# A recurrent scan over half the key channels at a time, with a new order of the products around it

## The edit

A unit is now half of the key channels (2 tiles) of two value columns: again 400 elements, in 16 units, first the 8 of the first half, then the 8 of the second. `Z`, the start state and the decays (two banks) are laid out to match. Values, keys and receptance are projected and kept by halves, the decay mix comes first, the receptance mix and most projections go between the spreads, the gate's mix comes after unit 11. The rounding of `fWr` and its rest come after the products of the scan, two fillers before the centering and most fillers behind it are gone, and the gated bias products stand behind the `collect`s and the variance.

```diff
-        Z = place(RS, KT, T)
+        Z = place(2 * RS, KT // 2, T)
...
-        LERP_ORDER, XF_ORDER = (VAL, W, KEY, REC, GATE), (VAL, W, KEY)
-        PROJ_BANK = {VAL: 1, KEY: 2, REC: 0, GATE: 4}
+        LERP_ORDER, XF_ORDER = (W, VAL, KEY, REC, GATE), (W, VAL, KEY)
+        PROJ_BANK = {VAL: (2, 3), KEY: (4, 3), REC: (0, 1), GATE: (0, 0)}
         VB_BANKS = [5, 6, 2]
-        W_BANK = 7
+        W_BANKS = (7, 4)
...
+            def spread(n):
+                h, t = n // UNITS, 2 * (n % UNITS)
...
+                if n >= len(VB_BANKS):
+                    pe.wait_ge(a_done, n - len(VB_BANKS) + 1)
+                for i in range(2):
+                    for part in (1, 0):
+                        mm = pe.matmul(PS[:, VB_BANKS[n % len(VB_BANKS)], i * (N // 2):(i + 1) * (N // 2)], pick[:, t + i, :],
+                                       flat(v2[part][:, 2 * h:2 * h + 2, :]), start=(part == 1), stop=(part == 0))
+                mm.then_inc(vb_full, 1)
+            def collect(n):
+                h = n // UNITS
...
+                for t in (2 * (n % UNITS), 2 * (n % UNITS) + 1):
+                    j, i = t % VQ, t // VQ
+                    pe.matmul(PS[j * DH:(j + 1) * DH, Y_BANK, h * (N // 2):(h + 1) * (N // 2)], gather[:, i, :],
+                              flat(Z[:, h * RS + t, :, :]), start=(i == 0), stop=(i == RS // VQ - 1)).then_inc(y_full, 1)
...
             mix_first(0)
-            mix_first(1)
-            for f in LERP_ORDER[:4]:
+            keep_warm(2, 3, ident)
+            for f in LERP_ORDER[:3]:
                 mix_product(f)
...
+            project(VAL, "Wv", (0, 1), v_tiles)
...
+            project(KEY, "Wk", (0, 1), k_tiles)
             spread(0)
             spread(1)
-            project(REC, "Wr", (0, 1))
+            mix_first(1)
             spread(2)
-            project(REC, "Wr", (2,))
+            mix_product(REC)
             spread(3)
-            project(REC, "Wr", (3,))
+            project(VAL, "Wv", (2,), v_tiles)
             spread(4)
+            project(VAL, "Wv", (3,), v_tiles)
+            spread(5)
+            project(REC, "Wr", (0,), r_tiles)
+            spread(6)
+            project(REC, "Wr", (1,), r_tiles)
+            spread(7)
+            pe.wait_ge(v_kept, 2)
+            project(KEY, "Wk", (2, 3), k_tiles)
+            spread(8)
+            pe.wait_ge(lerp_done, LERP_ORDER.index(REC) + 1)
+            project(REC, "Wr", (2,), r_tiles)
+            spread(9)
+            project(REC, "Wr", (3,), r_tiles)
+            spread(10)
+            pe.wait_ge(r_kept, 1)
             mix_product(GATE)
...
+            spread(11)
             collect(0)
             collect(1)
+            pe.wait_ge(rk_done, 1)
+            pe.matmul(PS[:, RK_BANK, 0:N], const("rk_sum"), flat(rk), start=True, stop=True).then_inc(rk_full, 1)
+            spread(12)
             collect(2)
             collect(3)
             pe.wait_ge(lerp_done, GATE + 1)
+            project(GATE, "Wg", (0,), g_tiles)
+            spread(13)
+            project(GATE, "Wg", (1,), g_tiles)
+            spread(14)
+            project(GATE, "Wg", (2,), g_tiles)
             spread(15)
-            collect(4)
-            for t in range(5, 9):
-                collect(t)
+            project(GATE, "Wg", (3,), g_tiles)
+            for n in range(4, 2 * UNITS):
+                collect(n)
             project_gate_bias(0)
-            project_gate_bias(1)
-            for t in range(9, RS):
-                collect(t)
-                if t == 10:
-                    project_gate_bias(2)
-            keep_warm(2, 7, ident)
...
             outer(0)
+            for n in range(2 * UNITS):
+                if n + 1 < 2 * UNITS:
+                    outer(n + 1)
+                scan(n)
+                if n == 2:
+                    interpolate(REC)
+                if n == 6:
+                    split_values(1)
+                if n == 10:
+                    dve.wait_ge(ku_done, KT)
+                    dve.wait_ge(r_kept, 2)
+                    dve.tensor_tensor(rk, r32, rk, ALU.mult).then_inc(rk_done, 1)
+                if n == 11:
                     interpolate(GATE)
...
             mix(REC)
+            for n in BY_POOL:
+                if n == UNITS + 1:
+                    mix(GATE)
+                if n % UNITS == 0:
+                    pool.wait_ge(r_kept, n // UNITS + 1)
+                pool.wait_ge(scan_done, n + 1)
+                pool.tensor_tensor(pair_of(n).rearrange("p i m t -> p i (m t)"), pair_of(n).rearrange("p i m t -> p i (m t)"),
+                                   twice(half_of(r32, n)), ALU.mult).then_inc(p_pool, 1)
             for k in range(KT):
                 pool.wait_ge(fw_hi, k + 1)
```

More of the change, by code:

```diff
@@ L23 @@
 VQ = 4
+UNITS = RS // 2
 MIX = 32
@@ L244, in tiles, with pair_of, half_of, twice @@
             return v.rearrange("p (m t) -> p m t", t=T)
+        def pair_of(n):
+            return Z[:, 2 * n:2 * n + 2]
+        def half_of(v, n):
+            h = n // UNITS * (KT // 2)
+            return v[:, h:h + KT // 2]
+        def twice(v):
+            return v.rearrange("p (o m) t -> p o (m t)", o=1).to_broadcast([P, 2, N // 2])
         def bank(b):
@@ L262, in xattn_rwkv_kernel @@
         RES_BANKS = (6, 2, 7, 5)
-        MIX1_BANK, DEC1_BANK, DEC2_BANK = 0, 7, 0
-        MIXF_BANKS = [2, 3, 4, 5, 1]
-        LERP_ORDER, XF_ORDER = (VAL, W, KEY, REC, GATE), (VAL, W, KEY)
-        PROJ_BANK = {VAL: 1, KEY: 2, REC: 0, GATE: 4}
+        MIX1_BANK, DEC1_BANK, DEC2_BANK = 0, 0, 6
+        MIXF_BANKS = [4, 1, 3, 1, 0]
+        LERP_ORDER, XF_ORDER = (W, VAL, KEY, REC, GATE), (W, VAL, KEY)
+        PROJ_BANK = {VAL: (2, 3), KEY: (4, 3), REC: (0, 1), GATE: (0, 0)}
         VB_BANKS = [5, 6, 2]
-        W_BANK = 7
+        W_BANKS = (7, 4)
         Y_BANK, RK_BANK, CENTER_BANKS, GNVAR_BANK, GNSTD_BANKS = 3, 1, (2, 6), 7, (5, 1)
         WO_BANKS, FK_BANKS, FR_BANK, FV_BANKS = (4, 0), (0, 1, 3, 4), 2, 5
-        BY_VECTOR = [RS - 1]
-        BY_POOL = [t for t in range(RS) if t not in BY_VECTOR]
+        BY_VECTOR = [2 * UNITS - 1]
+        BY_POOL = [n for n in range(2 * UNITS) if n not in BY_VECTOR]
         def sem(name):
@@ L314, in xattn_rwkv_kernel @@
             "dec1_full", "decay_tanh", "dec2_full", "decay_exp", "decay_done")
-        proj_full = sem("projections_full")
+        v_tiles, k_tiles, r_tiles, g_tiles = sems("value_tiles", "key_tiles", "receptance_tiles", "gate_tiles")
         v_kept, v_hi, v_lo, k_kept, r_kept, pick_done = sems(
@@ L577, in mix_first @@
                         pe.wait_ge(xxx_done, 2 * (k + 1))
-                    mm = pe.matmul(PS[0:width, MIX1_BANK + part, 0:T], mix_w1[:, k, at:at + width],
+                    mm = pe.matmul(PS[0:width, MIX1_BANK, 0:T], mix_w1[:, k, at:at + width],
                                    xxx[:, k, :], start=(k == 0), stop=(k == KT - 1))
@@ L582, in mix_product @@
             def mix_product(f):
-                if f == 0:
+                if f == LERP_ORDER[0]:
                     pe.wait_ge(l1_in["mix_w2"], 16)
@@ L587, in mix_product @@
                     pe.wait_ge(mixing_set, 3)
-                if f == GATE:
-                    pe.wait_ge(v_kept, 1)
                 pe.wait_ge(mix_tanh, 1 + f // 3)
@@ L595, in mix_product, with project @@
                 mm.then_inc(mixf_full, 1)
-            def project(f, name, tiles=range(KT)):
+            def project(f, name, tiles, done):
                 if 0 in tiles:
@@ L604, in project @@
                         pe.wait_ge(xf_done, XF_ORDER.index(f) + 1)
-                    if f == REC:
-                        pe.wait_ge(dec_exp, KT)
                 for m in tiles:
                     for k in range(KT):
-                        mm = pe.matmul(PS[:, PROJ_BANK[f], m * T:(m + 1) * T], l1_w[name][:, k, m * P:(m + 1) * P],
+                        mm = pe.matmul(PS[:, PROJ_BANK[f][m // 2], m * T:(m + 1) * T], l1_w[name][:, k, m * P:(m + 1) * P],
                                        xf[f][:, k, :], start=(k == 0), stop=(k == KT - 1))
-                    mm.then_inc(proj_full, 1)
+                    mm.then_inc(done, 1)
@@ new lines, in spread @@
+            def spread(n):
+                h, t = n // UNITS, 2 * (n % UNITS)
+                if n == 0:
+                    pe.wait_ge(pick_done, VQ)
+                    pe.wait_ge(v_lo, 1)
+                if n == 1:
+                    pe.wait_ge(dec_exp, KT)
+                if n == UNITS:
+                    pe.wait_ge(v_lo, 2)
+                if n >= len(VB_BANKS):
[5 more added lines that the diff above has]
+                mm.then_inc(vb_full, 1)
@@ new lines, in collect @@
+            def collect(n):
+                h = n // UNITS
+                if n == 0:
+                    pe.wait_ge(k_kept, 2)
+                    pe.wait_ge(ku_done, KT)
+                if n in BY_VECTOR:
+                    pe.wait_ge(p_dve, BY_VECTOR.index(n) + 1)
+                else:
```

(138 more changed lines are left out.)

## What the kernel has to compute

```python
sx = shift(xa) - xa
m = tanh((xa + sx * maa_x) @ maa_w1) @ maa_w2      # five mixes: w, k, v, r, g
xw, xk, xv, xr, xg = (xa + sx * (maa_j + m_j) for each j)
w = exp(-exp(time_decay + tanh(xw @ decay_w1) @ decay_w2))
r, k, v = xr @ Wr.T, xk @ Wk.T, xv @ Wv.T
g = silu(xg @ Wg.T)
def step(s, inp):                                  # s is 16 x 16 for each head
    a = k_l[..., :, None] * v_l[..., None, :]
    out = einsum('bhs,bhst->bht', r_l, faaaa * a + s)
    return a + w_l[..., None] * s, out
y = scan(step, s0, (k, v, w, r))
y = group_norm(y) * gn_w + gn_b
x = x + (y * g) @ Wo.T
# then a channel mix: sigmoid(xr2 @ fWr.T) * (relu(xk2 @ fWk.T) ** 2 @ fWv.T)
```

## Baseline

| | |
|---|---|
| time, median of 3 runs | 154.69 us (154.57 to 155.3) |
| profiled execution's own time | 154.84 us |
| span in the profile, slowest core | 153.0 us (cores: 151.2 to 153.0) |
| PE busy | 144.9 us, 95% |
| DVE busy | 99.5 us, 65% |
| ACT busy | 76.7 us, 50% |
| POOL busy | 31.7 us, 21% |
| granted TensorE clock, mean | 0.998 on the slowest core |

### One profiled run, no edit

How to read it: one execution, slowest core, us unless ns; L and a number is a source line. 1 busy time by engine, 2 the same in 40 slices (tenths; PEclk the granted TensorE clock), 3 DMA queues, 4 the chain that set the end, 5 groups by cost and what they waited for, 6 DMA issues and landing times.

```text
span 153.0 us, 2760 instructions; the slowest of 8 cores (151.2 to 153.0 us)
## 1 busy us (share of the span) xinstructions
PE 144.9 (95%) x1047; PEld 117.5 (77%) x1047; DVE 99.5 (65%) x245; ACT 76.7 (50%) x194; POOL 31.7 (21%) x54
## 2 busy tenths in 40 slices
PE   7999999999998999999999799999899999999991
PEld 5288888687776789898877699999469356888890
DVE  0684674788595275966765664558999993357712
ACT  3331453785584478977765983171300942019510
POOL 2000000000038000000002004900998778000000
PEclk9999999999999999999999999999999999999999
DMA  5999999999985289999999400000000000000001
GB/s 144 247 311 307 347 336 345 340 328 241 271 292 248 113 298 326 327 317 321 325 347 334 143 2 4 0 2 0 0 4 0 0 0 0 4 0 0 0 0 54
DMA packets 4886, 25.57 MB, mean 167 GB/s; under 512 B 660, under 2 KB 989, under 8 KB 2442
## 3 DMA queue, kind: packets, MB, share of 16 engines
q1 hardware_dynamic: 4870, 25.40, 51.5%
q10 hardware_dynamic: 4, 0.00, 0.0%
HBM read 25.20 MB, written 0.20 MB: 166 GB/s over the span
## 4 chain that ended last, share of the span: by engine, by line
PE 79%; DVE 7%; ACT 4%; POOL 4%; DMA 2%; issue 1%; ACTq 0%; DVEq 0%
PE PS L610 10%; PE PS L553 9%; PE PS L387 8%; PE PS L367 6%; PE PS L368 6%; PE PS L369 6%; POOL arena L1285 3%; PE PS L458 3%; PE PS L661 3%; PE PS L750 3%; PE PS L670 3%; PE PS L495 3%; PE PS L647 2%; PE PS L593 2%; PE PS L425 2%; DMA arena<-in_mask 2%
## 5 line engine op out<-in xcount | busy, mean ns | idle before, releaser
L553 PEld LDWEIGHTS PS<-arena 128*128 128x128 f32 x128 | 16.3, 191 | 1.7 <-issue 0.4
L1285 POOL TENSOR_TENSOR arena<-arena 128x400 f32<-128x400 f32 x15 | 15.3, 1041 | 10.1 <-ACT arena L933 7.3
L553 PE MATMUL PS<-arena 128*128 128x100 f32 x128 | 16.2, 273 | 0.2 <-DVE arena L1070 0.2
L610 PE MATMUL PS<-arena 128*128 128x100 f32 x128 | 15.9, 275 | 0.3 <-POOL arena L1272 0.3
L610 PEld LDWEIGHTS PS<-arena 128*128 128x128 f32 x128 | 15.5, 191 | 0.7 <-issue 0.6
L1165 DVE TENSOR_TENSOR_SCAN arena<-PS,arena 128x400 f32<-128x400 f32 x16 | 15.5, 972 | 0.0
L374 PE MATMUL PS<-arena 128*128 128x128 f32 x84 | 12.2, 293 | 1.0 <-POOL arena L1236 1.0
L374 PEld LDWEIGHTS PS<-arena 128*128 128x128 f32 x84 | 11.3, 204 | 2.0 <-POOL arena L1236 1.0
L803 ACT ACTIVATE arena<-arena 100x461 f32<-100x461 f32 x16 | 10.7, 673 | 3.8 <-DVE arena L1015 3.8
L1245 POOL TENSOR_TENSOR arena<-arena 100x512 f32<-100x512 f32 x2 | 2.5, 1269 | 43.4 <-DMA arena<-in_mlp_b 43.4
L1083 DVE TENSOR_TENSOR down_w_lo<-arena,down_w_hi 128x512 fp32r<-128x512 f32 x16 | 11.0, 686 | 0.5 <-ACT down_w_hi L858 0.4
(11 more groups left out here) (190 smaller groups left out, 314.9 us busy)
## 6 DMA issues: line engine op xcount, KB each, us to landing
arena<-in_up_w SPq DMA_DIRECT2D x4, 1024.0 KB, 21.3
arena<-in_down_w SPq DMA_DIRECT2D x4, 1024.0 KB, 21.7
arena<-in_hk SPq DMA_DIRECT2D x4, 488.0 KB, 7.2
arena<-in_mix_w SPq DMA_DIRECT2D x1, 1280.0 KB, 7.0
arena<-in_v_w SPq DMA_DIRECT2D x1, 1024.0 KB, 11.5
arena<-in_q_w SPq DMA_DIRECT2D x2, 512.0 KB, 12.9
arena<-in_out_w SPq DMA_DIRECT2D x1, 1024.0 KB, 10.2
arena<-in_Wv SPq DMA_DIRECT2D x1, 1024.0 KB, 10.3
```

The lines of the kernel that those rows point to most:

```text
L553: mm = pe.matmul(PS[:, UP_BANKS + j % 4, 0:T], up_w[:, j // UP_TILES, k, (j % UP_TILES) * P:(j % UP_TILES + 1) * P], normed[:, k, :], star ...
L610: mm = pe.matmul(PS[:, PROJ_BANK[f], m * T:(m + 1) * T], l1_w[name][:, k, m * P:(m + 1) * P], xf[f][:, k, :], start=(k == 0), stop=(k == K ...
L1285: pool.tensor_tensor(Z[:, t, :, :], Z[:, t, :, :], r32, ALU.mult).then_inc(p_pool, 1)
```

## A guess before measuring

Bound by TensorE and, from 102.0 us on, VectorE. Twelfth scan 118.5 us, gate tiles full about 125, ScalarE to 131, output projection 135.0 against 132.34, 2.7 us later: 157.4 us, range 154.0 to 162.0.

## Measured

The edit cost 4.2% of the run time.

The changed kernel takes 161.47 us (median, 160.86 to 162.56) against 154.63 us: ratio 1.0417, 95% interval 1.0374 to 1.0461. It is slower by 6.8 us. Medians are over all executions, while ratios and their intervals leave out executions in the chip's slower state, so kernels that lie close together are compared by their ratios.

The account below looks back on a forecast made before the run.

Parts of the forecast that it names:

- The late gate: Gate mix only after the twelfth scan at 118.5 us: gate tiles full about 125 us, output projection 2.7 us later.
- the early start: VectorE begins with two of four key tiles and the decay: first outer product near 97.3 us instead of 102.0.
- the scans' end: End of VectorE's scans: moves little, to about 128 us.
- four gate tiles and three spreads 4.9: TensorE's products after the gate mix take 4.9 us, within 6.5 us from the twelfth scan to full gate tiles.
- The ScalarE term: After the gate tiles, ahead of group norm squares: silu 0.5, eight scalings 2.5, table load 1.28, four roundings 1.5: 131 us.
- The risk of narrow products: Spreads on TensorE become 200 columns wide, no row shows a rounded product that narrow; a risk upward, no size given.
- The way to the other side: VectorE and gate chain do not stall, early start survives: output projection 1.5 us earlier, 153.2 us; faster 0.17.

## Review

### Why the prediction missed the size

**The main cause.** The change makes the mix of the gate only after the twelfth of sixteen scans, behind a receptance sum for which TensorE, with the next spread queued behind it, waits. TensorE runs dry twice, for 1.67 and 2.67 us, VectorE then waits 4.07 us for a spread that stands behind the first gate tile, and behind the gaps the clock is granted at 0.50 for 6.7 us, in which three gate tiles and two spreads take nearly twice their time (a gate tile is one of the four pieces of the gate's projection, a spread the two or four products that put a unit's values on the key channels). Shown: with unused products in the gaps the kernel took 158.86 us instead of 161.47, so 2.6 us are the clock (2.3 by the ratios, 1.0417 and 1.0271); with the gate mix one scan earlier, ScalarE's weight roundings ahead of the gate and the remaining gap filled it took 155.57 us, a ratio of 1.0014 (0.9974 to 1.0055) to the kernel before. With the roundings left where the change has them, the earlier mix and the filler alone take the ratio from 1.0417 to 1.0041 (1.001 to 1.0073): wait and clock together are nine tenths of the loss. The step from 1.0271 to 1.0041, 3.6 us, is the wait with the clock whole. The edit that makes the mix earlier also puts the receptance product and its sum later; how the 3.6 us divide between the two waits was not tried.

**The late gate, forecast and right in mechanism.** The prediction said that the scans start 4.7 us earlier, that the twelfth scan ends at 118.5 us, and that the gate mix behind it delays the gate tiles and the output projection. The scans start at 96.79 us instead of 102.01, 5.2 us earlier, and the twelfth scan ends at 119.0. It also said that the early start is eaten by work moved between the scans, and it was. What it said of the scans' end, outside its sum, missed: the scans were to end at about 128 us, little moved, and ended at 130.55 instead of 125.82, as VectorE waited 4.07 and 1.09 us for two spreads that stand behind gate tiles.

**The step that failed: "four gate tiles and three spreads 4.9".** That term took rows at full clock for products that stand behind waits of TensorE which follow from the prediction's own times. The stretch took 8.4 us; with the gaps filled it took 5.2. So 157.4 us is a forecast of the kernel with its clock whole, which measured 158.86, and the low clock adds 2.6. Of the 1.5 us between 157.4 and 158.86 the twelfth scan's end explains 0.5; the rest was not traced. From the last gate tile to the output projection the prediction had 10.0 us and the trace has 9.65. In the kernel before the clock could not be seen to matter: it was 1.00 in each stretch around the scans. What could be seen was that it filled its waits between the collects and the output projection with seven unused products, and that the change leaves one of them and puts none into the two new waits. The Trainium skill, "TensorE: Matmul & The Clock Gate", section "What's actually happening", says that a monitor sets the array's clock by how busy TensorE has been recently; the trace agrees, 0.33 us of work in 3.0 us and then 0.50.

**The ScalarE term.** The prediction led the chain through silu, scalings, a table load and four roundings (1.5 us), because all stand ahead of the group norm's squares. They did stand there, from 133.31 us, and the squares did end last, but TensorE had its own chain (collects 2.8 us, a bias product 1.1, centering 0.8, a second bias product 1.0) and waited for the squares for only 0.51 us: with only the roundings moved ahead the time was 160.89 us instead of 161.47, and in the kernel with an early gate and a filler the move was worth 0.4 us by the ratios. So of the 1.5 us that the sum gave to the roundings about 0.5 were on the path.

**The risk of narrow products.** The 200-column products carry no surprise: a spread is 0.45 us in four products against 0.39 in two, 1 us of TensorE's time over sixteen spreads, and a kernel that keeps them all came out level with the one before.

**The way to the other side.** The prediction's strongest way to a faster kernel was that neither VectorE nor the gate chain stalls, so that the output projection starts 1.5 us earlier than before and the time is 153.2 us. With the chain repaired (the earlier mix, the roundings ahead, the gap filled) that gain did not come: 155.57 us, level. In its trace the scans start 4.9 us earlier than before (97.14 us instead of 102.01), end 0.4 us earlier (125.45 instead of 125.82), the collects end 0.8 us earlier, and the output projection starts 0.3 us later (132.62 instead of 132.34). On VectorE the receptance mix (0.55 us), a second split of the values (0.69 and 1.08 us), a receptance product of 1.17 us instead of 0.54 and waits of 0.86, 0.32 and 0.54 us for spreads stand between the scans. Behind the collects stand all four bias products, where the kernel before had one and some unused products. How much each of these is worth by itself was not tried.

### What to carry to other kernels

When work is re-ordered so that one engine starts sooner, follow the latest input of the next stage as well: here the scans started 5 us sooner and the gate's mix, which nothing in the scans needs, was queued behind twelve of them. A worked-out gap on TensorE can cost more than its own length: price what stands behind it at the low clock too, or fill it. In a program of eight cores a gap that lowers the clock on some cores costs nearly as if it did on all, as the slowest sets the time. And an engine that starts sooner helps only as far as that lead reaches the end: here 4.9 us of it at the first scan were 0.4 at the last.

### What the runs showed of the hardware

In the kernel whose gate mix is one scan earlier, a single wait of 1.70 us on TensorE stands ahead of the first gate tile, and behind it the clock was 0.50 on seven of the eight cores of the profiled execution, but not on all: with the same instructions everywhere, core 2 kept 1.00 and spanned 153.9 us, core 6 fell to 0.978 in the mean and spanned 156.5. In the changed kernel core 0 had lost its clock already by the receptance sum (1.26 us instead of 0.94), core 3 only behind the second gap. Seven unused products of 128 columns, 1.76 us in all, in the wait of 1.70 us kept the mean clock at 0.997 or more on every core in 18 of the 21 executions of the two kernels that have them; in one of the other three a single core fell to 0.989.

Two VectorE instructions on SBUF operands took more than twice as long while GpSimd worked. Splitting 200 columns of values took 0.27 and 0.37 us with GpSimd idle, 0.70 and 1.08 us while GpSimd multiplied, as the changed kernel's timeline shows. The Trainium skill, "GPSIMD Engine Reference", section "Specifications", says that GpSimd shares its SBUF interfaces with VectorE, with contention for VectorE instructions in a two-port mode or with two SBUF inputs; the trace agrees for the subtraction, which has two SBUF inputs (0.37 and 1.08 us); whether the cast, with one, ran in a two-port mode no view shows. The scans, which read PSUM too, took 0.98 us at 97.76 us with GpSimd idle and 0.98 at 106.55 with it multiplying.

```profile
93.92 0.27 DVE L1184 CAST v_values_hi<-arena 128x200 fp32r<-128x200 f32 x1 [1.50 <-ACT arena L923]
94.22 0.37 DVE L1186 TENSOR_TENSOR v_values_lo<-arena,v_values_hi 128x200 fp32r<-128x200 f32 x1
...
107.45 0.70 DVE L1184 CAST v_values_hi<-arena 128x200 fp32r<-128x200 f32 x1
108.18 1.08 DVE L1186 TENSOR_TENSOR v_values_lo<-arena,v_values_hi 128x200 fp32r<-128x200 f32 x1
```
